# Four graph layers on one core: joint network's products placed in pieces between layer 0's units and its projection

**Trace summary.** The page is one execution under the profiler, slowest core; times in us unless marked ns, Lnnn a source line. Parts: engine busy times, 40 slices in busy tenths (PEclk is TensorE's granted clock), DMA queues, the critical chain, the costliest instruction groups (busy, mean ns, idle before and its releaser), DMA issues.

```text
span 508.7 us, 8460 instructions
## 1 busy us (share of the span) xinstructions
PE 473.4 (93%) x3008; PEld 383.3 (75%) x3008; DVE 358.1 (70%) x1187; ACT 229.1 (45%) x429; POOL 286.4 (56%) x396
## 2 busy tenths in 40 slices
PE   3988999999999999999999999999999999998791
PEld 2747577996689786896779876896779776896591
DVE  2145834767789776877779776977779776876666
ACT  3393347224563347534583257534583347523010
POOL 1247356552778338853688328953688338853522
PEclk9998897799989999999989999999999999999877
DMA  8606000600016001410016000420016000000002
GB/s 258 151 1 207 1 1 1 206 2 1 0 43 207 0 1 34 152 66 1 1 43 207 1 1 21 162 68 1 1 43 207 0 1 27 17 1 2 0 22 63
DMA packets 32607, 28.28 MB, mean 56 GB/s; under 512 B 4025, under 2 KB 24630, under 8 KB 32566
## 3 DMA queue, kind: packets, MB, share of 16 engines
q1 hardware_dynamic: 32566, 27.75, 17.4%
HBM read 23.55 MB, written 4.19 MB: 55 GB/s over the span
## 4 chain that ended last, share of the span: by engine, by line
PE 80%; DVE 11%; issue 3%; DMA 2%; POOL 2%; ACT 1%; SPq 0%; POOLq 0%; DVEq 0%; ACTq 0%
PE bank L608 11%; PE bank L473 11%; PE bank L522 11%; PE bank L488 8%; PE bank L551 7%; PE bank L466 5%; PE bank L716 4%; PE bank L531 3%; PE bank L505 3%; PE bank L620 3%; PE bank L496 3%; PE bank L697 3%; PE bank L584 2%; DVE x L1041 2%; DVE hT L1036 2%
## 5 line engine op out<-in xcount | busy, mean ns | idle before, releaser
L551 PE MATMUL bank<-w,hT 128*128 128x128 f32 x512 | 68.3, 284 | 1.4 <-ACT hT L868 1.4
L473 PE MATMUL bank<-adjT,x1s 128*128 128x512 f32 (+2 forms) x144 | 63.0, 560 | 4.5 <-DVE x1s L1198 4.5
L522 PE MATMUL bank<-aggT,w 128*128 128x512 f32 x128 | 65.7, 636 | 0.3
L1301 POOL TENSOR_TENSOR adjD<-adjT,epsI 128x512 f32<-128x512 f32 x16 | 20.3, 1270 | 80.1 <-ACT adjT L808 80.1
L551 PEld LDWEIGHTS bank<-w,hT 128*128 128x128 f32 x512 | 63.5, 199 | 1.8 <-ACT hT L868 1.8
L868 ACT ACTIVATE hT<-hT,rmsc 128x512 f32<-128x512 f32 x64 | 43.0, 714 | 42.3 <-DVE hT L1036 42.1
L608 PE MATMUL bank<-vs,adjT 128*128 128x128 f32 x512 | 61.9, 277 | 0.0
L608 PEld LDWEIGHTS bank<-vs,adjT 128*128 128x128 f32 x512 | 59.9, 194 | 0.0
L831 ACT ACTIVATE hT<-bank,b1c 128x512 f32<-128x512 f32 x64 | 46.3, 723 | 21.4 <-PE bank L522 21.4
L808 ACT ACTIVATE adjT<-bank 128x512 f32<-128x512 f32 x64 | 38.0, 596 | 38.4 <-PE bank L466 38.4
L466 PEld LDWEIGHTS bank<-con,adjn_both 128*128 128x128 f32 x256 | 33.4, 150 | 26.0 <-issue 18.8
(11 more groups left out here) (141 smaller groups left out, 958.6 us busy)
## 6 DMA issues: line engine op xcount, KB each, us to landing
adjn_both<-adj SPq DMA_DIRECT2D x15, 1024.0 KB, 8.2
xin<-x SPq DMA_DIRECT2D x16, 256.0 KB, 7.8
out<-yout SPq DMA_DIRECT2D x16, 256.0 KB, 2.7
adjn_both<-adj SPq DMA_DIRECT2D x2, 512.0 KB, 5.4
gw<-L_gnn_W SPq DMA_DIRECT2D x1, 640.0 KB
gw<-L_gnn_W SPq DMA_DIRECT2D x5, 128.0 KB
w<-L_gnn_W SPq DMA_DIRECT2D x2, 256.0 KB, 7.0
con<-shape_constants SPq DMA_DIRECT2D x1, 332.5 KB, 3.0
```

What stands on the lines that cost most here:

```text
L473: last = mm(bank[3 + s][:, lo * P:hi * P], x1s[r][s][:, j, :], adjT[r][s][:, j, lo * P:hi * P], start=(j == 0), stop=(j == NB - 1))
L522: mm(hidden_bank(s, k)[:, :], w1[:, k * P:(k + 1) * P], aggT[s][:, :], start=True, stop=True).then_inc(hid_ps, 1)
L551: last = mm(b[:, i * P:(i + 1) * P], hT[s][:, k, i * P:(i + 1) * P], w2[:, k, :], start=(k == 0 and i == 0), stop=(k == HB - 1 and i == NB ...
```

**Timings so far.**

- median of 3 runs: 505.59 us (504.08 to 514.43)
- the profiled execution's own time: 510.61 us
- its span in the trace: 508.7 us
- mean granted TensorE clock: 0.950 of full speed
- TensorE matmul busy: 473.4 us (93%)
- VectorE busy: 358.1 us (70%)
- ScalarE busy: 229.1 us (45%)
- GpSimd busy: 286.4 us (56%)
- chain that ended last: PE 80%, DVE 11%, issue 3%, DMA 2%, POOL 2%

**Computes.**

```python
def _L0(x, adj):                       # D = 128, H = 512
    h = (eps * x + adj @ x) @ W1 + b1
    h = silu(h * rsqrt(mean(h * h) + 1e-6) * rms_weight)
    return h @ W2 + b2

def _L1(x, adj):
    d = (adj.sum(-1) + 1e-5) ** -0.5
    return (d[:, None] * adj * d[None, :]) @ (x @ weight) + bias

def _L2(x, adj):                       # the joint network: 5 groups of the first 25 nodes, hidden 256
    fused = zeros_like(x)
    for g, idx in enumerate(GROUPS):
        h   = relu(A_norm(adj, idx) @ (x[idx] @ W1[g]) + b1[g])
        out = relu(A_norm(adj, idx) @ (h @ W2[g]) + b2[g])
        fused[idx] += softmax(fusion_w)[g] * out
    return fused

def _L3(x, adj):
    xn  = layernorm(x) * gamma + beta
    pre = xn @ W_self + ((I - A_norm) @ xn) @ W_neigh
    return softplus(pre)
```

**Modification.** TensorE: the products of the joint network become functions and are called in pieces. x2's product goes between the second and third hidden unit block of graph 0; the first layer's ten products go in four pieces among hidden units, its two halves in banks 5 and 6 in place of one; the second layer's go in three pieces; the last product moves behind the last piece of `project0(0, ...)`; `hidden(1, 3)` moves behind `spread_rms(0)`. VectorE: `joints_input` goes ahead of the degrees, the relu is made in two halves, and the other steps of the joints move as TensorE's do. ScalarE: Silu's table is asked for ahead of `neighbours0(1)`, and ygT's eviction goes between the hidden units of graph 0. GpSimd: `last_scale(t - 2, 0)` and `l2_scale` move up.

```diff
@@ TensorE
-                    for k in range(HB):
-                        hidden(0, k)
...
+                def joints_first(k, gs):
+                    if k == 0 and gs[0] == 0:
+                        pe.wait_ge(ygT_sb, u + 1)
+                    for g in gs:
+                        at = g * 2 * JOINTS
+                        last = mm(bank[5 + k][:, at:at + 2 * JOINTS], gw1[:, g, k * P:(k + 1) * P],
+                                  ygT[:, :, g, :], start=True, stop=True)
+                    if gs[-1] == NG - 1:
+                        last.then_inc(hg_ps, 1)
+
+                def joints_second(gs):
+                    if gs[0] == 0:
+                        pe.wait_ge(hg_sb, HB2 * (u + 1))
...
+                else:
+                    hidden(0, 0)
+                    hidden(0, 1)
+                    if two_:
+                        joints_up()
+                    hidden(0, 2)
+                    hidden(0, 3)
+                    if two_:
+                        joints_first(0, (0, 1))
+                    hidden(1, 0)
+                    if two_:
+                        joints_first(0, (2, 3, 4))
+                    hidden(1, 1)
+                    if two_:
+                        joints_first(1, (0, 1, 2))
+                    sum_squares(0)
+                    hidden(1, 2)
+                    if two_:
+                        joints_first(1, (3, 4))
+                    joint_adjacency_rows()
+                    spread_rms(0)
+                    hidden(1, 3)
+                    if two_:
+                        joints_second((0, 1))
+                    joint_adjacency()
                     project0(0, 0)
+                    if two_:
+                        joints_second((2, 3))
+                    project0(0, 1)
                     sum_squares(1)
-                    project0(0, 1)
-                if two_:
-
-                    pe.wait_ge(vg_sb, u + 1)
-                    for s in range(2):
-                        last = mm(bank[6][0:GI, s * D:(s + 1) * D], ahatT[r][s][0:GI, :], vg[0:GI, s, :],
-                                  start=True, stop=True)
-                    last.then_inc(og_ps, 1)
-                if one:
+                    if two_:
+                        joints_second((4,))
+                    project0(0, 2)
+                    if two_:
+                        joints_rows()
                     spread_rms(1)
-                    project0(0, 2)
                     project0(0, 3)
+                    if two_:
+                        joints_out()
@@ ScalarE
                 if one:
+                    if three:
+                        A(table[:, :], zeros[:, 0:1], ACT.Silu)
                     neighbours0(1)
-                    hidden(0)
+                    hidden(0, (0, 1))
                 if two_:
                     act.wait_ge(yg_ps, u + 1)
...
                 if one:
+                    hidden(0, (2, 3))
                     hidden(1)
@@ VectorE
+                if one and two_:
+                    joints_input(rA_sb, mv1_sb)
                 if one:
                     dve.wait_ge(deg_ps, t + 1)
...
+                if two_:
+                    joints_relu(0)
+                if one:
+                    mean_square(0)
+                if two_:
+                    joints_relu(1)
+                if one:
+                    normalise(0, 0)
+                    dve.wait_ge(bdT_ps, t + 1)
...
+                    last.then_inc(ahT_sb, 1)
+                    for k in range(1, HB):
+                        normalise(0, k)
+                    add_squares(1)
+                    joint_adjacency()
+                if three and one:
+                    result(t - 2, 1)
+                if ending(t):
+                    softplus_stats(t - 2, 0)
+                if one:
+                    mean_square(1)
+                if two_:
+                    joints_columns()
+                if two_ and one:
+                    l2_norm_rest(0)
+                if two_:
+                    joints_rows()
+                if two_ and not one:
+                    l2_norm_rest(0)
                 if one:
                     normalise(1, 0)
+                if two_:
+                    joints_out()
+                if one:
                     normalise(1, 1)
                 if two_:
                     l2_norm_rest(1)
@@ GpSimd
+                if three and one:
+                    last_scale(t - 2, 0)
                 if one:
                     add_squares(0)
                 if three and one:
-                    last_scale(t - 2, 0)
-                if three and one:
                     last_scale(t - 2, 1)
+                if two_:
+
+                    pool.wait_ge(l1_step, 3 * u + 3)
+                    l2_scale(1, NB, vB[:, :, 1:NB], rest_step, 6 * u)
                 if one:
                     inverse_rms(0)
                     add_squares(1)
-                if two_:
-
-                    pool.wait_ge(l1_step, 3 * u + 3)
-                    l2_scale(1, NB, vB[:, :, 1:NB], rest_step, 6 * u)
```

More of the change, by code:

```diff
@@ L669, in body, with joints_up @@
                     last.then_inc(deg_ps, 1)
-                    for k in range(HB):
-                        hidden(0, k)
-                if two_:
+                def joints_up():
                     pe.wait_ge(x2_sb, c(1))
@@ L678, in body @@
                     last.then_inc(yg_ps, 1)
[L679 to L683, removed]
-                if one:
-                    hidden(1, 0)
-                    hidden(1, 1)
-                    hidden(1, 2)
-                if two_:
[L690 to L698, removed]
@@ L699, in body @@
-                if two_:
-                    last.then_inc(hg_ps, 1)
-                if one:
+                def joints_first(k, gs):
[7 more added lines that the diff above has]
+                        last.then_inc(hg_ps, 1)
@@ new lines, in joints_second @@
+                def joints_second(gs):
+                    if gs[0] == 0:
+                        pe.wait_ge(hg_sb, HB2 * (u + 1))
+                    for g in gs:
+                        at = g * 2 * JOINTS
+                        for k in range(HB2):
+                            last = mm(bank[6][:, at:at + 2 * JOINTS], gw2[:, g, k, :], hg[:, k, g, :],
+                                      start=(k == 0), stop=(k == HB2 - 1))
+                    if gs[-1] == NG - 1:
+                        last.then_inc(vgT_ps, 1)
@@ new lines, in joints_rows, with joints_out @@
+                def joints_rows():
+                    pe.wait_ge(vgT_sb, u + 1)
+                    for s in range(2):
+                        last = tp(bank[5][0:GI, s * D:(s + 1) * D], vgT[:, s, :, :].rearrange("p g i -> p (g i)"), ident)
+                    last.then_inc(vg_ps, 1)
+                def joints_out():
+                    pe.wait_ge(vg_sb, u + 1)
+                    for s in range(2):
+                        last = mm(bank[6][0:GI, s * D:(s + 1) * D], ahatT[r][s][0:GI, :], vg[0:GI, s, :],
+                                  start=True, stop=True)
+                    last.then_inc(og_ps, 1)
@@ L703, in body, with joint_adjacency_rows @@
+                def joint_adjacency_rows():
                     pe.wait_ge(bd_sb, t + 1)
@@ L707, in body, with joint_adjacency @@
                     last.then_inc(bdT_ps, 1)
[L708 to L719, removed]
+                def joint_adjacency():
                     pe.wait_ge(ahT_sb, t + 1)
@@ L724, in body @@
                     last.then_inc(ahA_ps, 1)
-                if two_:
-                    pe.wait_ge(vgT_sb, u + 1)
-                    for s in range(2):
-                        last = tp(bank[5][0:GI, s * D:(s + 1) * D], vgT[:, s, :, :].rearrange("p g i -> p (g i)"), ident)
-                    last.then_inc(vg_ps, 1)
-                if one:
+                if not one:
+                    joints_up()
+                    project1(0, 1)
+                    for j in range(NB):
+                        neighbours1(1, j, 1)
+                    project1(1, 1)
+                    joints_first(0, range(NG))
+                    joints_first(1, range(NG))
+                    joints_second(range(NG))
+                    joints_rows()
[4 more added lines that the diff above has]
+                    if two_:
+                        joints_up()
+                    hidden(0, 2)
[18 more added lines that the diff above has]
+                    joint_adjacency()
@@ L823, in softplus, with hidden @@
                         A(wide(sp[s][:, :, :]), wide(pre[s][:, :, :]), ACT.Softplus).then_inc(sp_act, 1)
-                def hidden(s):
+                def hidden(s, ks=range(HB)):
                     if isinstance(t, int) and t == 0 and s == 0:
                         act.wait_ge(l0_in, 16 * L0_LOADS)
-                    for k in range(HB):
+                    for k in ks:
                         act.wait_ge(hid_ps, 4 * (2 * t + s) + k + 1)
@@ L1068, in body @@
```

(36 more changed lines are left out.)

**Estimate beforehand.** TensorE was taken to pace the kernel where the change acts. 6 to 9.9 us added, less 1.6 of waits and about 4 of clock, gave plus 0.4 to 4.3, with some for spread_rms(0): 510 us, range 500 to 520.

**Outcome.** New time over old: 1.0282, so slower.

The changed kernel takes 520.94 us (median of 5 runs, 516.61 to 522.96) against 504.84 us before (median of 5 runs, 504.08 to 514.43). The ratio, which is formed from runs in the fast state alone, is 1.0282 (95% interval 1.0236 to 1.0328), slower by 2.8%; the two medians lie 16.1 us or 3.2% apart. The profiled execution is the fastest of the five, 516.61 us with a span of 514.6 us.

A forecast was written before the change was run, and what follows sets the result against it.

The forecast's parts named there:

- TensorE paces this stretch and the change can save it only waits: In the 14 us from 320 TensorE is busy 13.32 us; no matmul goes, so only waits or clock can be saved.
- the waits for hg that could be saved: TensorE's rare waits on the joint network's input hg, three times, 1.6 us in all, counted as taken away.
- Moving the joints' columns and rows later puts their own round trips between larger products, where they are covered: Joint network's columns and rows: their round trips, moved later, are covered by larger products; no term in the sum.
- The trip of og through VectorE becomes exposed: Last joint product to fusion: TensorE stands about 1.4 us in each of seven pairs, 9.9 us, or 6 with shorter L1147.
- A gain of about 4 us of clock: Small matmuls spread among large ones may avoid two or three clock dips like 0.72 over 6 us, 1.7 us each.
- The wait on r stays: Second re-transposition: TensorE's 4.1 us in six times stays, as VectorE has the same row of work between og and r.
- An extra for the spread of graph 0's rms behind GpSimd's scaling step: At spread_rms(0): some time added because GpSimd's l2_scale stands ahead of its inverse root; 0.6 us a pair in the slower case.
- its way to slower: Exposed og (9.9 us), no clock gain and GpSimd's wait (4 us) give 518 us; slower by over 2% had chance 0.20.

**Why the prediction was wrong.**

The words first. A pair is the stretch from the start of one body to the start of the next, in a body that holds both halves. vg is the joint network's second layer in rows, which VectorE copies out of TensorE's bank and the network's last product needs. og is what VectorE makes of that product, and the fusion on TensorE needs it. r is a sum further down VectorE's order that the next re-transposition on TensorE needs.

The main cause: the change makes every pair 2.29 us longer at full clock (58.97 against 56.68 us), 16.0 us in seven, and 2.13 us of it come from the second half of the joint network's chain, which was cut up and moved late. With that half put back on TensorE and VectorE, and the first layer still in pieces, the kernel took 503.5 us and 56.84 us a pair. The 2.29 us part like this, each from a difference of measured pair lengths:

| part | us a pair | from |
|---|---|---|
| a GpSimd addition falls on VectorE's scalings ahead of vg | 0.95 | 58.97 - 58.02, the addition alone moved away |
| the rest of the second half in pieces and late | 1.18 | 58.02 - 56.84 |
| first layer in pieces, two banks, Silu's table, GpSimd's order | 0.16 | 56.84 - 56.68 |

Within the middle row the trace has two new waits of TensorE: 0.84 us for og, and 0.35 us for Silu's output ahead of the first piece of the projection, where eight small products (1.06 us) now stand in place of twenty (2.43 us). Together they are 1.19 us. Neither was taken out alone with the rest left as it was, so their shares are read from the trace and not shown by a run.

The forecast was 510 us in a range of 500 to 520, about no change; 520.94 us were measured. Its points:

- TensorE paces this stretch and the change can save it only waits: this held. The matmuls are the same 3008, and the waits for hg that could be saved were worth 1.6 us before and 1.1 us after.
- "Moving the joints' columns and rows later puts their own round trips between larger products, where they are covered": this is the step that failed. The forecast put it at nothing, and it cost 0.95 us a pair. TensorE waits 0.7 us for vg in every pair, 5.3 us in all. The forecast counted only TensorE's work in between and not VectorE's: ahead of vg's copy VectorE has three scalings (0.85 us alone) and a product, and GpSimd's addition of 1.33 us now falls on the scalings and makes them 1.81 us. With that addition moved to a place where GpSimd stood idle the wait went and the kernel took 514.0 us, 58.02 us a pair. With vg's copy put ahead of the scalings the wait only moved to og (10.9 us in place of 5.9), and the kernel stayed at 520.9 us. The 0.35 us for Silu's output is missing in the forecast too: by the trace, products that now come later had covered it.
- The trip of og through VectorE becomes exposed, 1.4 us a pair, 6 to 9.9 us in all: the mechanism is right, and the 5.9 us of waits measured lie at the foot of that range. The wait is 0.85 us and not 1.4, since the relu took 0.29 us instead of 0.91; that 0.91 was itself a collision with a GpSimd addition, which no longer falls there. The price of a late last product can be more than the wait on og, though. In the kernel before with only this product moved late a pair grew by 1.60 us: 0.84 us for og, 0.39 us for GpSimd's inverse rms, which the product had covered, 0.05 us more for r, and 0.32 us that no wait explains. And what TensorE pays is VectorE's delay, not the stand at og: with a piece of the projection put in front of the fusion (in the kernel with the addition moved away) the wait on og went, waits of 0.61 us for Silu's output and 0.97 us for r took the place of 0.84 and 0.73, and the pair stayed at 58.02 us. From og to the end of r VectorE worked for 3.30 us without a gap, with the piece and without it.
- A gain of about 4 us of clock: not seen in the medians, whose 16.1 us are what the pairs alone give at full clock. The timed executions of the changed kernel had a mean granted clock of 0.958 to 0.974. The fastest one (0.974, 516.61 us) shows no dip from body 2 to body 6; the profiled one of the kernel before (0.950) had dips in bodies 2, 3 and 4, each making the pair 57.9 us instead of 56.68, and none in bodies 5 and 6, which run the same instructions. Counting on fewer dips was a bet on something that varies from one execution to the next.
- The wait on r stays: held, 4.1 us before and 4.4 after, in six times each. That it stays beside the new waits, instead of absorbing them, is what makes them add up.
- An extra for the spread of graph 0's rms behind GpSimd's scaling step: not there, 0.5 us in two times.
- Two of its sums are a little off, which changes nothing above: with 0.42 us for the relu the trip of og comes to 6.4 us and not 6, and its way to slower (9.9 and 4 us on 505.6) to 519.5 us and not 518.

The collision is what the Trainium skill describes in "SBUF — State Buffer", section "Who interferes with whom": VectorE and GpSimd share one pair of ports, VectorE's copies and tensor_scalar take it in their two-port mode, and the one that comes second blocks. This case agrees on the delay: three f32 scalings of 128x128 take 0.85 us, and 1.81 us when a GpSimd addition of 128x512 starts among them. By "VectorE: DVE Perf Modes", section "Mode 2×_2P — use both read ports for one tensor", f32 tensor_scalar from SBUF to SBUF can run in that mode. Of this kind are the scalings, half of hg's relu (0.29 us free, 0.83 us under an addition) and og's relu (0.29 and 0.92 us). But they are not all that was stretched: VectorE's sum of two tensors (pre, 128x512), which is no tensor_scalar, took 0.92 us at 304.10 in the kernel before, where it overlapped a GpSimd operation of 128x512, and 0.68 us at 309.12, where it overlapped only small ones. Had the rows of the two engines been laid side by side before, the 0.91 us of og's relu would have given it away.

**What to carry to other kernels.**

Before a step of a chain between two engines is moved, lay the other engine's order beside it: a trip is covered only if that engine is free when the product arrives, and what stands ahead of it in its order must be counted at its stretched length if it can meet a large elementwise operation of GpSimd. A late step in the order of VectorE delays all that follows in it, so filling TensorE's wait with other work gave nothing here, where the next thing needed lies further down the same order. Cutting a block of small products into pieces also takes cover away from whatever stands behind the block. Measure such changes by the length of one pair at full clock: the pairs of one kernel agreed within 0.1 us, so that 0.16 us could be told, while two kernels with the same pair of 58.02 us had profiled spans 3 us apart from the start-up alone.

**What the runs showed of the hardware that was not expected.**

- Not every GpSimd operation stretches VectorE's scalings. Under GpSimd's power of 128x24 elements, recorded as 4.17 us from 329.45, three scalings at 331.67 took 0.85 us; under the addition of 128x512, 1.33 us, they took 1.81 us. So the recorded length of a GpSimd operation does not tell whether VectorE is held up. Whether the number of elements does was not tried alone.
- The same kind of collision has a second place in the changed kernel: the first four scalings of the result took 2.06 us at 312.82 under GpSimd's addition of squares (312.76, 1.27 us), where they took 1.11 us before. TensorE's wait for the squares' sum behind it is 0.35 us a pair; with the second half of the chain put back it was still there (3.8 us in all), and a pair cost only 0.16 us more than before. It was not tried alone.

```profile
312.76 1.27 POOL L1404 TENSOR_TENSOR sqT<-sqT 128x512 f32<-128x512 f32 x1
...
312.82 2.06 DVE L1046 TENSOR_SCALAR yout<-pre,mv,rs 128x128 f32<-128x128 f32 x4 [0.64 <-POOL rs L1327]
```

- The dips of the granted clock in the kernel before came at the same place, from some 10 to 16 us after the start of the body, in bodies 2 to 4, and were absent from bodies 5 and 6 with the same instructions. In body 4 the middle 2 us of the dip were granted 0.50, the lower of the clock's two levels, with TensorE busy for 6.00 of 6.00 us. With the second half of the chain put back and the first layer's pieces kept, the mean clock was 0.970 to 0.979 in ten executions, against 0.956 to 0.963 before. But the kernel before with only its last product late, whose small products still stand in whole blocks, was granted 0.975 to 0.977 as well. So the pieces are not shown to be the cause, and this stays open.
